# A decoder layer's last batch: two normalizations and every second eviction of cross probabilities move from ScalarE to VectorE

**Trace summary.** How to read it: one execution, slowest core, us unless ns; L and a number is a source line. 1 busy time by engine, 2 the same in 40 slices (tenths; PEclk the granted TensorE clock), 3 DMA queues, 4 the chain that set the end, 5 groups by cost and what they waited for, 6 DMA issues and landing times. The chain is left out here.

```text
span 2250.0 us, 57977 instructions
## 1 busy us (share of the span) xinstructions
PE 2130.6 (95%) x19370; PEld 1644.0 (73%) x19370; DVE 1951.9 (87%) x7968; ACT 1705.4 (76%) x4754; POOL 1425.8 (63%) x1678
## 2 busy tenths in 40 slices
PE   5799999999999999999999999999999999999974
PEld 4577777777787777777777777777777777777742
DVE  5679988989988899998888998889899888999864
ACT  3687778887777888777888777788877778887732
POOL 2567666666776666676666677666667766666621
PEclk8899999999999999999999999999999999999986
DMA  5010111111110110111011011111111111111100
GB/s 163 10 34 25 37 26 34 27 34 28 37 37 24 36 27 25 37 37 36 23 28 37 25 37 37 26 33 27 35 27 37 37 25 35 27 31 31 32 15 10
DMA packets 85397, 74.64 MB, mean 33 GB/s; under 512 B 18544, under 2 KB 79344, under 8 KB 85104
## 3 DMA queue, kind: packets, MB, share of 16 engines
q1 hardware_dynamic: 85104, 70.93, 11.8%
HBM read 45.72 MB, written 8.39 MB: 24 GB/s over the span
## 5 line engine op out<-in xcount | busy, mean ns | idle before, releaser
L1397 POOL TENSOR_TENSOR prob<-prob,precs 128x512 f32<-128x512 f32 x512 | 528.8, 1040 | 567.5 <-DVE precs L1010 563.6
L1305 ACT ACTIVATE prob<-prob,nmax 128x256 f32<-128x256 f32 x1024 | 508.7, 504 | 45.4 <-DVE nmax L1003 45.4
L1003 DVE CUSTOM_DVE_ANT_0 prob<-bank,alibi 128x256 f32<-128x256 f32 x1024 | 371.5, 420 | 24.3 <-PE bank L721 23.9
L1312 ACT COPY pT<-bank 128x512 f32<-128x512 f32 x512 | 303.2, 592 | 57.3 <-PE bank L617 56.8
L617 PE MATMUL bank<-ident,prob 128*128 128x128 f32 x2048 | 318.4, 278 | 6.9 <-ACT pT L1312 4.1
L1329 ACT ACTIVATE px<-px,nmx 128x128 f32<-128x128 f32 x1024 | 313.7, 398 | 4.3 <-DVE nmx L1112 4.3
L617 PEld LDWEIGHTS bank<-ident,prob 128*128 128x128 f32 x2048 | 232.3, 141 | 59.9 <-issue 39.7
L740 PE MATMUL bank<-pT,v_sb 128*64 128x256 f32 x2048 | 249.3, 385 | 1.6 <-DVE qq_lo L994 1.3
L1112 DVE CUSTOM_DVE_ANT_0 px<-bank,mask 128x128 f32<-128x128 f32 x1024 | 226.4, 287 | 7.2 <-PE bank L800 4.9
L740 PEld LDWEIGHTS bank<-pT,v_sb 128*64 128x64 f32 x2048 | 136.0, 136 | 99.0 <-issue 37.4
L629 PE MATMUL bank<-w_hi,x_hi 128*128 128x256 f32 (+1 forms) x512 | 192.3, 376 | 13.9 <-POOL x_lo L1377 10.8
(11 more groups left out here) (214 smaller groups left out, 5999.2 us busy)
## 6 DMA issues: line engine op xcount, KB each, us to landing
raw<-in_xT SPq DMA_DIRECT2D x32, 256.0 KB, 3.0
xtok<-in_x SPq DMA_DIRECT2D x32, 256.0 KB, 3.0
kx_tok<-in_ctx SPq DMA_DIRECT2D x32, 256.0 KB, 3.1
raw<-in_ctxT SPq DMA_DIRECT2D x32, 256.0 KB, 3.4
kx<-k_sin SPq DMA_DIRECT2D x256, 32.0 KB, 2.0
vs<-vx SPq DMA_DIRECT2D x64, 128.0 KB, 2.5
out_y<-x SPq DMA_DIRECT2D x32, 256.0 KB, 3.2
cellk<-in_cell SPq DMA_DIRECT2D x32, 64.0 KB, 3.8
```

The source lines that it names most:

```text
L1003: v.tensor_tensor_reduce(out=prob[:, (2 * p + q) % SLOTS, c, :], in0=psum[SCORES[c]][:, q * L:(q + 1) * L], in1=alibi[:, p % 2, :], scale= ...
L1305: nc.scalar.activation(prob[:, (2 * p + q) % SLOTS, c, :], prob[:, (2 * p + q) % SLOTS, c, :], ACT.Exp, bias=nmax[:, i:i + 1], scale=-1.0, ...
L1312: nc.scalar.copy(pT[:, p % 2, :, :, q * P:(q + 1) * P].rearrange("p c k n -> p (c k) n"), bank[:].rearrange("p (c n) -> p c n", c=4)).then ...
L1397: g.tensor_tensor(prob[:, n % SLOTS, :, :], prob[:, n % SLOTS, :, :], precs[:, 2 * n:2 * n + 2].unsqueeze(2).to_broadcast([P, 2, L]), ALU. ...
```

**Starting point.**

| what | value |
|---|---|
| time, median of 3 | 2248.18 us (2247.89 to 2251.64) |
| profiled execution's own time | 2251.79 us |
| its span, first to last instruction | 2250.0 us |
| TensorE busy | 2130.6 us (95%) |
| VectorE busy | 1951.9 us (87%) |
| ScalarE busy | 1705.4 us (76%) |
| GpSimd busy | 1425.8 us (63%) |
| TensorE's granted clock, mean | 0.979 |
| 2170 to 2180 us: TensorE / VectorE / ScalarE busy, clock | 6.04 / 7.86 / 1.37 us of 10, 0.72 |
| 2190 to 2200 us | 7.74 / 4.58 / 7.45 us of 10, 0.76 |
| 2210 to 2220 us | 2.47 / 3.87 / 1.09 us of 10, 0.50 |
| 2235 to 2250 us | 4.86 / 4.73 / 1.09 us of 15, 0.50 |

**Task.**

```python
x = layernorm(x + attn(x))             # 16 heads of 64, 4 kv heads, rope, alibi
x = layernorm(x + xattn(x, ctx, cell)) # 16 heads of 16, windows of 64, masked softmax
x = layernorm(x + ffn(x))              # bitlinear: activations quantized to 127 levels, ternary weights

def ffn(x):
    gate = silu(bitlinear(x, w_gate))
    up = bitlinear(x, w_up)
    return bitlinear(gate * up, w_down)
```

**Modification.** For batch 31 alone, the evictions `TX s, 1` and the operations `X2` and `out` are taken from ScalarE's list and put into VectorE's, with the same waits on TensorE. `X2` and `out` become a subtraction of the mean and a multiplication by the reciprocal root, so they read the mean itself and don't wait for the bias that GpSimd works out after the root (it still does). TensorE's and GpSimd's lists are unchanged.

```diff
 "dve" (tail)
-        (30, 'HS', 1), (31, 'SX', 0), (30, 'HC', 0), (31, 'SX', 1), (30, 'HT', 0), (30, 'HC', 1), (31, 'SX', 2),
-        (31, 'SX', 3), (30, 'D', 0), (30, 'HT', 1), (30, 'D', 1), (30, 'ZS'), (31, 'BX', 0), (31, 'BX', 1), (31, 'OS'),
-        (31, 'NO'), (31, 'PO'), (31, 'FS'), (31, 'QN'), (31, 'QC'), (31, 'XQ'), (31, 'U', 0), (31, 'U', 1), (31, 'HS', 0),
+        (30, 'HS', 1), (31, 'SX', 0), (30, 'HC', 0), (31, 'SX', 1), (31, 'TX', 0, 1), (30, 'HT', 0), (30, 'HC', 1), (31, 'SX', 2), (31, 'TX', 1, 1),
+        (31, 'SX', 3), (30, 'D', 0), (31, 'TX', 2, 1), (30, 'HT', 1), (30, 'D', 1), (31, 'TX', 3, 1), (30, 'ZS'), (31, 'BX', 0), (31, 'BX', 1), (31, 'OS'),
+        (31, 'NO'), (31, 'PO'), (31, 'FS'), (31, 'X2'), (31, 'QN'), (31, 'QC'), (31, 'XQ'), (31, 'U', 0), (31, 'U', 1), (31, 'HS', 0),
         (31, 'U', 2), (31, 'U', 3), (31, 'HC', 0), (31, 'HS', 1), (31, 'HT', 0), (31, 'HC', 1), (31, 'D', 0),
-        (31, 'HT', 1), (31, 'D', 1), (31, 'ZS'),
+        (31, 'HT', 1), (31, 'D', 1), (31, 'ZS'), (31, 'out'),
 "act" (tail)
-        (31, 'TX', 0, 1), (31, 'SX', 1), (31, 'TX', 1, 0), (31, 'TX', 1, 1), (31, 'SX', 2), (31, 'OX', 0),
-        (31, 'TX', 2, 0), (31, 'SX', 3), (31, 'TX', 2, 1), (31, 'TX', 3, 0), (31, 'TX', 3, 1), (31, 'OX', 1), (31, 'NO'),
-        (30, 'out'), (31, 'X2'), (31, 'G', 0), (31, 'G', 1), (31, 'G', 2), (31, 'G', 3), (31, 'out'),
+        (31, 'SX', 1), (31, 'TX', 1, 0), (31, 'SX', 2), (31, 'OX', 0),
+        (31, 'TX', 2, 0), (31, 'SX', 3), (31, 'TX', 3, 0), (31, 'OX', 1), (31, 'NO'),
+        (30, 'out'), (31, 'G', 0), (31, 'G', 1), (31, 'G', 2), (31, 'G', 3), 
 VectorE's steps
+                    elif kind == "TX":
+
+                        s, e = args
+                        dve.wait_ge(*at("TX_mm", b, 2 * s + e))
+                        v.tensor_copy(pTx[:, 4 * e:4 * e + 4, s % 2, :], bank[:].rearrange("p (h n) -> p h n", h=4))\
+                            .then_inc(sem["pTx_ready"], 1)
+                    elif kind == "X2":
+
+                        dve.wait_ge(*landed("stored", b - 1))
+                        dve.wait_ge(*at("f_rstd", b))
+                        dve.sem_inc(waits_passed, 1)
+                        for t in range(TT):
+                            ins = v.tensor_scalar(x2[:, t, :], y2[:, t, :], f_mv[:, t, 0:1], f_rstd[:, t:t + 1], ALU.subtract, ALU.mult)
+                        ins.then_inc(sem["x2_ready"], 1)
+                    elif kind == "out":
+                        dve.wait_ge(*at("z_rstd", b))
+                        dve.sem_inc(waits_passed, 1)
+                        for t in range(TT):
+                            ins = v.tensor_scalar(y3[:, t, :], y3[:, t, :], z_mv[:, t, 0:1], z_rstd[:, t:t + 1], ALU.subtract, ALU.mult)
+                        ins.then_inc(sem["out_ready"], 1)
```

**Forecast.** No engine is full in the last batch; a chain of short steps handing over bounds its end. Gains of 0.55 + 0.85 + 0.75, some 2.2 us of 2248.18, gave 2246.1 us, range 2243.8 to 2248.9.

**After the run.** New time over old: 0.9985, so close to no change.

| what | before | after |
|---|---|---|
| median of 20 runs each | 2250.9 us (2245.76 to 2256.14) | 2247.47 us (2243.57 to 2251.47) |
| ratio | | 0.9985, 95% interval 0.9978 to 0.9992 |
| profiled execution, span | 2250.0 us | 2243.4 us |

The change makes the kernel 3.4 us faster, with an interval of 1.8 to 5.0 us (0.0008 and 0.0022 of 2250.9). The median of the first three runs of before, 2248.18, lies in the lower third of the twenty.

A forecast was written before the change was run, and what follows sets the result against it.

The forecast's parts named there:

- A gain of about 0.1%, so within 0.2%: Whole kernel: some 2.2 us of 2248.18 faster; chance 0.91 within 0.2%, 0.06 faster and 0.03 slower by over 0.2%.
- The evictions: only the third of the four counts: Last batch's cross probabilities: VectorE's eviction starts about 2198.0, not 2199.10; about 0.55 of 0.9 us kept, nothing from earlier ones.
- VectorE's copy is some 0.1 us longer than ScalarE's: Eviction of transposed cross probabilities: VectorE's copy takes about 0.69 us, some 0.1 us longer than ScalarE's.
- The first norm: Norm ahead of the quantization: VectorE starts about 2216.1, takes 0.55 to 0.75 us, one hand-over goes; about 0.85 us gained.
- The second norm: Last norm before the final store, same form as the norm ahead of the quantization: about 0.75 us gained, store unchanged.
- VectorE has room for the copies: Last batch's cross attention: VectorE's own quantized half, due at 2198.80, is hardly delayed by the copy put before it.
- The way to a slower end: Copies hold VectorE at the previous batch's evictions; TensorE's lower clock lasts longer, a few matmul groups lose about 1 us each: 2250.5 us.

**Why the prediction was right, and what it missed.**

The main cause of the gain is that three pieces of work on the serial chain of the last batch end sooner: the evictions of transposed probabilities by 0.6 to 1.6 us, the norm ahead of the quantization by 0.65 us, the norm ahead of the store by 0.58 us. That is 1.9 to 2.9 us by the traces. Measured were 3.4 us with an interval of 1.8 to 5.0 us over 20 runs of each kernel. The evictions alone measured a ratio of 0.9996 (0.9986 to 1.0007) and the norms alone 0.9996 (0.9985 to 1.0006); these times agree with the parts' sizes but can't prove them; the sizes rest on the stretches in the traces, which for the norms agreed within 0.02 us in all profiles with the same placement. The other 23 runs of the kernel before had a median of 2248.42 us, only 0.95 us above the changed kernel, so what the measured 3.4 us hold beyond the 1.9 to 2.9 us may be chance.

- **A gain of about 0.1%, so within 0.2%.** Right in direction and size, and the time, 2247.47 us, fell into the range. Measured were 0.15% against 0.1% forecast. The absolute forecast of 2246.1 us started from 2248.18 us, the median of three runs; twenty gave 2250.9 us, and 23 others 2248.42 us, so the starting point is itself uncertain by 2 us. The forecast sum of 2.15 us lies between the 1.9 and 2.9 us of the traces partly by luck: the two norms were priced 0.37 us too high, the evictions 0.07 to 1.08 us too low.
- **The evictions: only the third of the four counts, 0.55 us; the earlier ones free ScalarE, but TensorE's order behind them is full.** This is the step that failed. It was read from a profile in which TensorE still had its low clock, 0.50, up to nearly 2195 us, and for such an execution it holds: 0.62 us. The transposes that waited started 1.01 us sooner behind the ones before them (1.47 instead of 2.48 us); VectorE's own eviction, which gates the down projection between, left 0.69 us of that, and the fourth eviction, slower on VectorE, gave 0.08 us back. In a second profile of the unchanged kernel the clock was up from 2190 us on, TensorE finished sooner, and ScalarE became the limit: evictions and exponentials from 2190.66 to 2197.35 us without a gap, and 7.60 us from the first transposes of the third of four groups of heads to the second half of the output, instead of 6.93. With the clock held at 1.00 by filler matmuls, the stretch from the second group of transposes to the second half of the output was 14.41 us with no eviction moved, 13.74 us with the third alone, and with all four 12.78 us, in two kernels without filler (all changes; the evictions alone) whose clock rose just before that stretch. Filler and all four evictions were never run together. So at the full clock the evictions give about 1.63 us, and 0.96 us of it comes from the other three, which the prediction put at nothing; it had ScalarE's exponentials 1.7 us sooner for the early ones, and they came 1.85 us sooner. One profile of before was taken for all of its executions.
- **VectorE's copy is some 0.1 us longer than ScalarE's.** Right: 0.69 against 0.58 us. It costs less than the wait for ScalarE that it replaces, 1.17 us for the bank of the third part.
- **The first norm, 0.85 us.** Measured 0.65 us. The operation took 0.73 us instead of 1.09, at the upper end of the 0.55 to 0.75 us worked out from a VectorE operation of 512 elements in 0.43 us: two instructions of 256 took 0.41 us each, not much less than one of 512. The start came 0.15 us behind the root, not 0.04. The hand-over to VectorE that goes was worth 0.01 us: the maximum followed the norm's end by 0.04 us before and 0.03 us after. The Trainium skill ("VectorE: DVE Perf Modes", "The perf-mode tier table") puts one-input operations on fp32 in SBUF at twice the base rate, and ("Why PSUM operands drop a tier") fp32 from PSUM at the base rate. The traces agree: one input of 1024 fp32 elements from SBUF (to bf16) took 0.69 us, as did the copy of 512 fp32 from PSUM.
- **The second norm, 0.75 us.** Measured 0.58 us, by the same two amounts: 0.36 us in the operation, 0.23 us in the start. The run ended 2.55 and 2.59 us behind the norm, with the same store.
- **VectorE has room for the copies.** Right: VectorE's own eviction of the quantized half started 1.27 us behind the start of its last step for the down projection, to the hundredth as before, with the copy in between.
- **The way to a slower end, TensorE's lower clock for longer.** Not seen. The clock's moment differs from execution to execution: in the last cross attention it rose at about 2195 us in one profile of before and at 2189 in another; with all changes at 2187 and 2183 us, with the evictions alone at 2185 and with the norms alone at 2188 us. A clock that rises late costs 1.7 us in one stretch, as much as the largest part of the change, and that is why the two first profiles stood 6.6 us apart: 3.1 us lay before the first changed operation, 1.7 us were the clock, 1.85 us the change. That split depends on where it is cut: of the two profiles of before, the one with the earlier clock had that stretch 1.61 us shorter, and the next one, limited by ScalarE, 0.67 us longer. In two of the three profiles with the evictions moved the clock rose at 2183.3 and 2184.9 us, 0.2 us before the first operation that the change moves (ScalarE's exponentials at 2183.47 and 2185.12 us), so there the change did not raise it. Whether it shifts the clock's average moment a little is not settled; six profiles are too few. The Trainium skill ("TensorE: Matmul & The Clock Gate", "What's actually happening") says that the number of matmuls at the low clock varies from run to run for one kernel; the two profiles of before agree.

**What to carry to other kernels.**

In a serial tail, which engine limits a stretch depends on TensorE's clock there, so a step called free because TensorE is busy at 0.50 should be priced at 1.00 too, or read from a second profile. Where an eviction waits behind a long operation of its engine, another engine with a gap at that time can take the eviction even if its copy is slower; how much of the wait reaches the end depends on what comes next (here 1.17 us of wait went, and 0.62 to 0.67 us arrived). An effect of 2 us in 2250 can be sized from stretches between fixed operations of the traces, when 20 runs of each kernel leave an interval of 3 us; compare only stretches at the same clock.

**What the runs showed of the hardware.**

Twenty-eight matmuls of 128x512 bf16 in TensorE's gaps kept the granted clock at 1.00 through a stretch in which it stood at 0.50 for 13 to 20 us without them. The scores groups and transposes there went from 1.99 to 1.09 us and from 1.11 to 0.66 us, and the end of the program came sooner: from VectorE's first rotary product of the last batch's cross queries to the last instruction it took 78.66 us with the filler (2168.24 to 2246.9) and no other change, against 83.04 and 82.35 us in the two profiles without. That is 3.7 to 4.4 us in one profile, as much as the whole change measured. The time can't confirm it: the kernel took 2248.72 us in its one run, beside one of 2256.30 us of the kernel before, and runs of the kernel before lay between 2243.5 and 2256.92 us. Two VectorE instructions of 256 fp32 elements took 0.73 us together, where one of 512 took 0.43 us (with a bf16 result), so splitting a row tile for its own mean and root costs about 0.3 us, as an estimate from these two rows, whose result types and scalars differ.
